# Four layers of masked Fourier mixing: the mask handed over turned and in planes, its product turned back by TensorE

## The diff under test

The host hands the mask over with s and t exchanged and with a plane of real and a plane of imaginary parts per row. The squares, their sum and the softmax then run without TensorE: logarithm and magnitudes read `qsum` in SBUF. VectorE multiplies raw mask and weights to `Et` (columns 0 to 255) and to the real part of `Ex` (the remaining columns of the rows that are needed); GpSimd makes the imaginary part of `Ex`. TensorE turns these products into PSUM, and VectorE copies them to `En`. The sum over j is formed by TensorE in the PSUM bank `YS`, with each product turned by `ident` and `turned`; `prod` gets a second buffer. `raw` has 7 buffers instead of 8, `wT` 3 instead of 4.

```diff
-RAW = 8
+RAW = 7
-AHEAD = 6
+AHEAD = 5
+MAIN = 2 * P
+def turned_planes(mask):
+    v = mask.view(np.float32).reshape(N, C, S, S, 2)
+    return np.ascontiguousarray(v.transpose(0, 1, 3, 4, 2)).reshape(N, C, S, 2 * S)
...
@@ scalar: log_magnitude
-                eng.wait_ge(qT_ready, t + 1)
-                wait(eng, Et_ready, past(t - 3))
-                eng.activation(wT[:, j % 4, :, :], QT[:, :, 0:S], ACT.Ln, bias=tiny2[:, 0:1]).then_inc(ln_done, 1)
+                eng.wait_ge(qsum_ready, t + 1)
+                if t >= 3:
+                    eng.wait_ge(Et_ready, past(t - 2))
+                    eng.wait_ge(Ex_ready, t - 2)
+                eng.activation(wT[:, t % 3, :, :], qsum[:, j % 2, :, :], ACT.Ln, bias=tiny2[:, 0:1]).then_inc(ln_done, 1)
@@ gpsimd
-                v = squares[:, :, :].rearrange("p m (t r) -> p m t r", r=2)
-                eng.tensor_tensor(qsum[:, j % 2, :, :], v[:, :, :, 0], v[:, :, :, 1], ALU.add).then_inc(qsum_ready, 1)
+                eng.tensor_tensor(qsum[:, j % 2, :, :], squares[:, :, 0, :], squares[:, :, 1, :], ALU.add).then_inc(qsum_ready, 1)
-            def sum_over_j(t, j, it, par):
-                eng.wait_ge(prod_ready, past(t + 1))
-                eng.wait_ge(acc_done, past(adds(it) + j - 1))
-                a = acc[:, par, :, :]
-                eng.tensor_tensor(a, a, prod[:, :, :], ALU.add).then_inc(acc_done, 1)
+            def rest_of_mask(t):
+                eng.wait_ge(w_ready, t + 1)
+                wait(eng, im_psum, t - 1)
+                eng.tensor_tensor(Ex[:, t % 2, 1, :, :], raw[:, t % RAW, 0:2, 1, MAIN:S], wT[:, t % 3, 0:2, MAIN:S],
+                                  ALU.mult).then_inc(Ex_ready, 1)
@@ tensor: transpose_squares, transpose_weights and transpose_raw go
+            def turn_mask(t, j):
+                eng.wait_ge(Et_ready, past(t + 1))
+                eng.wait_ge(Ex_ready, t + 1)
+                for ri in range(2):
+                    wait(eng, (En_re_ready, En_ready)[ri], t)
+                    for m in range(SCH):
+                        for k, n in ((0, P), (1, REST)):
+                            of = Et[0:n, ETSLOT[j % N], ri, k, m * P:(m + 1) * P] if m < 2 else Ex[0:n, t % 2, ri, k, :]
+                            a = 1024 * ri + m * SLOT + k * P
+                            last = turn(RE_IM[:, a:a + n], of)
+                    last.then_inc((re_psum, im_psum)[ri], 1)
+            def add_product(t):
+                eng.wait_ge(prod_ready, past(t + 1))
+                if t % N == 0:
+                    eng.matmul(YS[:, 0:2 * P], ident, zeros[:, :], start=True, stop=False)
+                for k, n in ((0, P), (1, REST)):
+                    for v, to in enumerate((ident, con("turned", ALLP))):
+                        last = eng.matmul(YS[0:n, k * P:(k + 1) * P], prod[:, t % 2, v, k * P:k * P + n], to,
+                                          start=False, stop=False)
+                if t % N == N - 1:
+                    last = eng.matmul(YS[:, 0:2 * P], ident, zeros[:, :], start=False, stop=True)
+                last.then_inc(acc_done, 1)
@@ vector
-                    eng.tensor_tensor_reduce(expT[:, j % 2, k, :], QT[:, k, 0:S], wT[:, j % 4, k, :], 1.0, 0.0,
+                    eng.tensor_tensor_reduce(expT[:, j % 2, k, :], qsum[:, j % 2, k, :], wT[:, t % 3, k, :], 1.0, 0.0,
                                              ALU.mult, ALU.max, kmax[:, j % 4, k:k + 1]).then_inc(kmax_done, 1)
-            def mask_natural(t, j, pieces):
+            def mask_natural(t, j):
-                eng.scalar_tensor_tensor(En[:, j % 2, 0, :, :], v[:, :, 0:HALF, 0], TINY, WN, ALU.add, ALU.mult)
-                eng.tensor_tensor(En[:, j % 2, 1, :, :], v[:, :, 0:HALF, 1], WN, ALU.mult).then_inc(En_ready, 1)
+                eng.tensor_copy(En[:, j % 2, 0, :, :], RE).then_inc(En_re_ready, 1)
+                eng.wait_ge(im_psum, t + 1)
+                eng.tensor_copy(En[:, j % 2, 1, :, :], IM).then_inc(En_ready, 1)
-            def mask_transposed_re(t, j, made):
-                eng.scalar_tensor_tensor(Et[:, ETSLOT[j % N], 0, :, :], RE, TINY, w, ALU.add, ALU.mult).then_inc(made, 1)
-            def mask_transposed_im(t, j, made):
-                eng.tensor_tensor(Et[:, ETSLOT[j % N], 1, :, :], IM, w, ALU.mult).then_inc(made, 1)
+            def mask_turned(t, j, halves):
+                eng.wait_ge(w_ready, t + 1)
+                wait(eng, tm_psum, past(halves))
+                wait(eng, im_psum, t - 1)
+                r, w, at = raw[:, t % RAW, :, :, :], wT[:, t % 3, :, :], ETSLOT[j % N]
+                eng.scalar_tensor_tensor(Et[:, at, 0, :, :], r[:, :, 0, 0:MAIN], TINY, w[:, :, 0:MAIN], ALU.add, ALU.mult)
+                eng.scalar_tensor_tensor(Ex[:, t % 2, 0, :, :], r[:, 0:2, 0, MAIN:S], TINY, w[:, 0:2, MAIN:S], ALU.add, ALU.mult)
+                eng.tensor_tensor(Et[:, at, 1, :, :], r[:, :, 1, 0:MAIN], w[:, :, 0:MAIN], ALU.mult).then_inc(Et_ready, 1)
...
```

More of the change, by code:

```diff
@@ L51 @@
 TMCOLS = 32
-ADDS = N - 1
 ETSLOT = (0, 1, 2, 3, 4, 1, 2, 3)
@@ L120, in sem @@
             return ctx.enter_context(nc.semaphore(name))
-        raw = sb("raw", P, RAW, SCH, 2 * S)
-        squares = sb("squares", P, SCH, 2 * S)
+        raw = sb("raw", P, RAW, SCH, 2, S)
+        squares = sb("squares", P, SCH, 2, S)
         qsum = sb("qsum", P, 2, SCH, S)
-        wT = sb("wT", P, 4, SCH, S)
+        wT = sb("wT", P, 3, SCH, S)
         expT = sb("expT", P, 2, SCH, S)
@@ L131, in smear_layers @@
         En = sb("En", P, 2, 2, SCH, HALF)
-        Et = sb("Et", P, TMJ + 1, 2, SCH, HALF)
+        Et = sb("Et", P, TMJ + 1, 2, SCH, MAIN)
+        Ex = sb("Ex", P, 2, 2, 2, S - MAIN)
         szT = sb("szT", P, SCH, N, 3 * B)
@@ L180, in smear_layers @@
         z_d = nc.dram_tensor("z_rows", (2, 2, 2, BI, HALF), F32, kind="Internal").ap()
-        QT = ps("QT", P, SCH, 512)
-        WR = ps("WR", P, 3 * 512)
+        TMB = ps("TMB", P, 512)
+        YS = ps("YS", P, 512)
+        RE_IM = ps("RE_IM", P, 4 * 512)
         IS = ps("IS", P, 2 * 512)
         SM = IS[:, 1024 - HALF:1024]
[L186 to L189, removed]
+        Z = IS[0:2 * 3 * B, 512:512 + HALF]
+        SUMS = YS[:, 2 * P:4 * P]
+        MEAN, VAR = IS[:, 0:G], IS[:, G:2 * G]
+        NB0 = 0
+        XI0 = NB0 + CP * N
+        NBJ0 = XI0 + CP
+        XJ0 = NBJ0 + CP * N
         def slots(bank, at, stride, count, size):
@@ L193, in slots @@
             return bass.AP(a.tensor, a.offset, [a.ap[0], (stride, count), (1, size)])
[L195 to L199, removed]
+        RE = slots(RE_IM, 0, SLOT, SCH, HALF)
+        IM = slots(RE_IM, 1024, SLOT, SCH, HALF)
         def con(name, rows):
@@ L230, in smear_layers @@
         z_laid = sem("z_laid")
-        im_taken = sem("im_taken")
-        last_psum = sem("last_psum")
         z_loaded = [sem(f"z_loaded{k}") for k in range(2)]
-        wr_ready = sem("wr_ready")
-        im_ready = sem("im_ready")
+        re_psum = sem("re_psum")
+        im_psum = sem("im_psum")
+        Ex_ready = sem("Ex_ready")
+        En_re_ready = sem("En_re_ready")
         En_ready = sem("En_ready")
-        Et_re_ready = sem("Et_re_ready")
         Et_ready = sem("Et_ready")
@@ L312, in lands, with slot @@
             return it * 2 + p // 2 + 1 - (it // C + 1 if p % 2 == 0 else 0)
-        def re_done(tiles):
-            return tiles - sum(l * C * N + 1 < tiles for l in range(LAYERS))
         from_one = (x_kept, y_psum, Et_ready, prod_ready, sig_psum, tm_copied, sm_psum, tm_psum, acc_done,
                     xT_psum, mixB_ready, Yt_ready, t1_psum, x_final, z_stored)
+        def slot(t):
+            return raw_loaded[t % RAW], 16 * (t // RAW + 1)
         def past(n):
@@ L344, in _, with load @@
         def _(eng):
-            def load(l, n, j):
-                eng.dma_start(raw[:, j % RAW, :, :],
-                              masks[l][j, n].rearrange("(m p) f -> p m f", p=P)).then_inc(raw_loaded[j % RAW], 16)
+            def load(t):
+                l, n, j = t // (C * N), t // N % C, t % N
+                eng.dma_start(raw[:, t % RAW, :, :, :].rearrange("p m r f -> p m (r f)"),
+                              masks[l][j, n].rearrange("(m p) f -> p m f", p=P)).then_inc(raw_loaded[t % RAW], 16)
             for s in from_one:
                 eng.sem_inc(s, 1)
-            load(0, 0, 0)
+            load(0)
             eng.dma_start(cst[:, :], const_d).then_inc(consts_loaded, 16)
@@ L379, in spread_z @@
                                   z_d[p % 2].rearrange("j r q t -> q j r t")).then_inc(z_loaded[p % 2], 16)
[L381 to L394, removed]
+            for t in range(TILES):
+                if t % 2 == 1 and (t - 1) % (C * N) > 0:
+                    spread_z(t // N, t % N // 2)
+                if t + RAW < TILES:
+                    eng.wait_ge(Et_ready, past(t + 1))
+                    eng.wait_ge(Ex_ready, t + 1)
+                    load(t + RAW)
             eng.wait_ge(x_final, past(C * LAYERS))
@@ L415, in take_squares @@
```

(121 more changed lines are left out.)

130 lines of the change are left out of this document (36 added, 94 removed).

## What the kernel has to compute

```python
def isoftmax(x, axis):
    soft = jax.nn.softmax(jnp.abs(x), axis=axis)
    return (soft * jnp.exp(1j * jnp.angle(x))).astype(x.dtype)

half = S // 2 + 1
sig = jnp.fft.fft(x, n=S, axis=-1)
mask = isoftmax(knowledge_mask, axis=-2)              # softmax of |mask| over s
prod = sig[:, :, None] * jnp.conj(sig)[:, None]
corr = jnp.mean(jnp.fft.irfft(prod[..., :half], n=S, axis=-1), axis=-1)
sm = jnp.einsum('bics,jcst->bijct', sig, mask)        # sums over s
colA = sig[:, None] * sm
tm = jnp.einsum('bjct,jcst->bjcs', sig, mask)         # sums over t
colB = sig[:, :, None] * tm[:, None]
smearA = jnp.fft.irfft(colA[..., :half], n=S, axis=-1)
smearB = jnp.fft.irfft(colB[..., :half], n=S, axis=-1)
entangled = jnp.cos(pol) * smearA + jnp.sin(pol) * smearB
mix = jnp.exp(-0.5 * jnp.square((corr - mean_i) / std_i))[..., None]
y = jnp.sum(mix * entangled + (1.0 - mix) * x[:, :, None], axis=2) / N
# per layer: x = x + conv(_gn(x)), _gn a group norm over 32 groups of S
```

## Where the time went without the edit

| what | value |
|---|---|
| time of the profiled execution | 2522.91 us (span 2521.1 us) |
| TensorE busy | 2344.1 us (93%) |
| ScalarE busy | 2258.7 us (90%) |
| VectorE busy | 2119.0 us (84%) |
| GpSimd busy | 2106.5 us (84%) |
| mean share of the DMA engines that the mask loads took | 66% |
| mean granted clock of TensorE | 0.987 |

### Its profile

One profiled execution on the slowest core, in us unless ns is written; L12 is line 12 of the kernel. 1 busy time (PEld: TensorE's weight loads), 2 busy tenths in 40 slices (PEclk: granted clock), 3 DMA queues, 4 the chain that ended last, 5 costly groups with the idle time before them and its releaser, 6 DMA issues.

```text
span 2521.1 us, 67542 instructions
## 1 busy us (share of the span) xinstructions
PE 2344.1 (93%) x24762; PEld 2212.8 (88%) x24762; DVE 2119.0 (84%) x5567; ACT 2258.7 (90%) x3440; POOL 2106.5 (84%) x1920
## 2 busy tenths in 40 slices
PE   3999999999899999999989999999998999999997
PEld 2898998989889989999988899989988989899896
DVE  5788888888788888888878888888887888888886
ACT  5899999999799999999969999999997999999993
POOL 3789899888588898889858889898985888889984
PEclk9999999999899999999989999999999999999999
DMA  6577676676467667767647667676774667667672
GB/s 219 169 226 215 214 233 217 212 233 208 160 196 227 219 212 231 224 206 234 214 147 219 214 219 218 222 223 207 230 218 151 213 218 228 213 216 228 213 221 53
DMA packets 286161, 525.87 MB, mean 209 GB/s; under 512 B 16777, under 2 KB 150281, under 8 KB 285705
## 3 DMA queue, kind: packets, MB, share of 16 engines
q1 hardware_dynamic: 285832, 521.55, 66.0%
HBM read 486.41 MB, written 35.07 MB: 207 GB/s over the span
## 4 chain that ended last, share of the span: by engine, by line
PE 58%; ACT 17%; DVE 9%; issue 9%; DMA 4%; POOL 2%; SPq 1%; DVEq 0%; ACTq 0%; POOLq 0%
PE IS L729 18%; PE WR L687 11%; PE QT L687 8%; PE IS L687 6%; PE WR L753 6%; ACT squares L418 5%; ACT wT L424 5%; ACT expT L435 4%; DVE expT L1008 4%; PE IS L849 3%; PE IS L878 2%; ACT wT L429 2%; DMA z_rows<-zrow 2%; DMA zspread<-z_rows 2%; PE IS L859 2%
## 5 line engine op out<-in xcount | busy, mean ns | idle before, releaser
L546 POOL TENSOR_TENSOR qsum<-squares 128x1152 f32<-128x1152 f32 x352 | 742.8, 2110 | 99.5 <-ACT squares L418 99.3
L418 ACT ACTIVATE squares<-raw 128x2304 f32<-128x2304 f32 x352 | 743.0, 2111 | 12.1 <-POOL qsum L546 12.1
L552 POOL TENSOR_TENSOR wT<-wT,expT 128x768 f32<-128x768 f32 x352 | 645.4, 1834 | 106.0 <-ACT expT L435 104.9
L435 ACT ACTIVATE expT<-expT,negk 128x384 f32<-128x384 f32 x1056 | 638.8, 609 | 44.7 <-DVE negk L1013 42.3
L1008 DVE CUSTOM_DVE_ANT_0 expT<-QT,wT 128x384 f32<-128x384 f32 x1056 | 529.5, 551 | 106.5 <-ACT wT L429 81.7
L424 ACT ACTIVATE wT<-QT,tiny 128x1152 f32<-128x1152 f32 x352 | 428.5, 1217 | 61.0 <-PE QT L687 58.5
L729 PE MATMUL IS<-En,sig_even 128*128 128x193 f32 x2304 | 424.7, 334 | 27.7 <-DVE prod L1057 26.9
L687 PE MATMUL QT<-cst,qsum 128*128 128x128 f32 x3168 | 412.0, 276 | 23.7 <-POOL qsum L546 17.0
L729 PEld LDWEIGHTS IS<-En,sig_even 128*128 128x128 f32 x2304 | 372.3, 190 | 55.4 <-issue 54.3
L429 ACT ACTIVATE wT<-wT 128x1152 f32<-128x1152 f32 x352 | 410.9, 1167 | 11.1
L687 PEld LDWEIGHTS QT<-cst,qsum 128*128 128x128 f32 x3168 | 361.0, 143 | 30.0 <-issue 17.6
(11 more groups left out here) (161 smaller groups left out, 3151.7 us busy)
## 6 DMA issues: line engine op xcount, KB each, us to landing
raw<-L_knowledge_mask SPq DMA_DIRECT2D x352, 1152.0 KB, 7.2
zspread<-z_rows SPq DMA_DIRECT2D x344, 193.0 KB, 3.4
z_rows<-zrow SPq DMA_DIRECT2D x344, 96.5 KB, 3.1
dft<-dft_table SPq DMA_DIRECT2D x1, 1152.0 KB, 16.4
xall<-x SPq DMA_DIRECT2D x1, 576.0 KB
out<-xall SPq DMA_DIRECT2D x1, 576.0 KB, 4.9
cst<-consts_table SPq DMA_DIRECT2D x1, 516.0 KB
xall<-x SPq DMA_DIRECT2D x1, 480.0 KB
```

Of the source, the lines that this page charges most:

```text
L418: eng.activation(squares[:, :, :], raw[:, j % RAW, :, :], ACT.Square).then_inc(squares_ready, 1)
L435: e = eng.activation(a, a, ACT.Exp, bias=negk[:, j % 4, k:k + 1], accum_out=zsum[:, j % 4, k:k + 1])
L546: eng.tensor_tensor(qsum[:, j % 2, :, :], v[:, :, :, 0], v[:, :, :, 1], ALU.add).then_inc(qsum_ready, 1)
L552: eng.tensor_tensor(w[:, 0:2, :], w[:, 0:2, :], e[:, 0:2, :], ALU.mult)
```

## A guess before measuring

Contention between VectorE and GpSimd was taken to bound the kernel: 4.0 + 5.5 us less about a tenth, 8.4 us per tile, times 352, plus some 90 us at the ends, gives 3050 us; range 2480 to 3250 us.

## Timing with the edit

The edit cost 50.7% of the run time.

The changed kernel takes 3819.95 us (median of 4 runs, 3815.88 to 3822.75); before it was 2534.81 us in the same comparison. The ratio is 1.5073, 95% interval 1.5045 to 1.5101: it became slower by half, far above the upper end of the forecast.

A forecast was written before the change was run, and what follows sets the result against it.

The forecast's parts named there:

- TensorE then no longer sets the pace: TensorE, busy 93% before: squares, weights and raw masks go, twelve product turns and four sums come, so it stops bounding.
- Two copies of the same 579 elements come, at about the same price: VectorE per tile: two copies cost about what mask operations of about 0.755 us did; with new products, +0.8 us.
- If they exclude each other for most of their length, 4.0 + 5.5 us less about a tenth is 8.4 us per tile: VectorE's two-SBUF-input operations (4.0 us) and GpSimd's work (5.5 us) nearly add up, to 8.4 us per tile.
- times 352, and some 90 us at the ends: Whole kernel: 8.4 us for each of 352 mask tiles, plus some 90 us at the ends, gives 3050 us.
- the way to the other side: VectorE and GpSimd overlap freely; VectorE's 2400 us sets the end, about 2470 us; faster was given 0.15.

## Afterwards

### Why the prediction was wrong in size and right in cause

The main cause of the measured outcome is that VectorE and GpSimd take turns. Six VectorE operations per tile (three magnitudes, three mask products) came to read two tensors from SBUF. While one of them runs, GpSimd's operations are held, and the other way round. With the same six operations reading one SBUF tensor, in the same order and of the same size, the kernel took 2692.92 us and not 3819.95: 1127 of the 1283 us lost. With one operand of the magnitudes moved from PSUM to SBUF in the kernel before, that kernel went from 2537.22 to 2829.66 us (one run).

The Trainium skill, "SBUF — State Buffer", section "Who interferes with whom", says that a VectorE instruction with two SBUF inputs contends with a GpSimd instruction that reads SBUF. The same section of the Trainium skill calls this contention an exclusive lock. The traces agree: operations of 0.52 us took up to 2.97 us, and a GpSimd addition of 2.63 us took 4.70 us while three VectorE products of together 2.1 us went first.

Point by point:

- "TensorE then no longer sets the pace": right. TensorE is busy 65% of the span. VectorE waited 16 us for the sums with the signal before its next product, and about 215 of 3817 us for TensorE in all.
- "Two copies of the same 579 elements come, at about the same price": right, 760 and 750 ns. The products alone, at their shortest in the changed kernel, cost what was estimated: 0.94 us for 768 elements and 0.41 us for 256.
- "If they exclude each other for most of their length, 4.0 + 5.5 us less about a tenth is 8.4 us per tile": here the forecast failed, by its size. That the two exclude each other was right, and so was the tenth. Wrong was to let a tile take only this sum. An ordinary step of the changed kernel, from one of GpSimd's additions of the squares to the next, takes 9.50 us. The shortest durations of VectorE's six operations make 3.8 us, those of GpSimd's five 6.0 us, together 9.9. In the ordinary step at least one of them is under way for 8.81 us, so they overlap by 1.07 us, about a tenth, in short pieces at the handovers. For the other 0.69 us neither runs: 0.53 us while VectorE forms the product with the mixing weight and a reciprocal that GpSimd waits for, and 0.15 us before the next addition. The forecast put that at nothing. Over the whole trace it is alike: one after the other, these operations and GpSimd's others would take some 3640 us; at least one of them was under way for 3295 us, and for 522 us none was. Of GpSimd's 6.0 us, 0.5 were missing as well: the addition of the squares, taken over at 2.11 us, needs 2.61 us once the two squares lie in planes and not side by side. With the squares put side by side again the changed kernel took 3631.76 us, 188 us less (one run).
- "times 352, and some 90 us at the ends": the second step that failed. The ends were right: the first addition starts at 23.7 us and the last 56.3 us before the end, 80 us together. But the mean time from one addition to the next is 10.65 us, 1.15 us above the ordinary step, because the steps that end a channel or begin a signal are longer, and they come in every channel. Over 351 steps that is some 400 us, and the forecast had nothing for it. The step's 1.1 us too little (9.50 against 8.4) makes nearly 390 us more. These two are the 770 us between forecast and measurement, but for some 20. The kernel before showed the long steps too: its ordinary steps are 5.6 to 6.4 us, and its mean from addition to addition is 7.0.
- "that the two overlap freely in steady state, and VectorE's own 2400 us sets the end, at about 2470 us", the way to the other side: too low as well. With VectorE's six operations replaced by ones that read a single SBUF tensor and multiply nothing, so without the collisions, the kernel still took 2692.92 us, 5.9% over the kernel before, although TensorE, ScalarE, VectorE and GpSimd had 2166, 2251, 2314 and 2263 us of work each. As far as that stand-in shows, the change would not have gained even then. The remainder lies in the channel-end and signal steps. Shortening GpSimd's addition there by 192 us in sum left the time at 2686.28 us, but made ScalarE's squares 83 us longer; the cause of the remainder stays open.

### What to carry to other kernels

Before work moves to VectorE beside a busy GpSimd, list for each VectorE operation how many of its tensors come from SBUF; where two do, add its time to GpSimd's instead of laying it beside; here about a tenth of the sum overlapped. Then add the operations of either engine for which the other has to wait. Operations with one operand in PSUM, or with a single tensor, stayed close to their shortest length here. A busy share does not show such a wait: compare the shortest duration of a line with its mean, and size a step by the mean over all tiles, since the special steps may carry a tenth or more of the time.

### What was not expected of the hardware

GpSimd's addition of 128 x 1152 elements takes 2110 ns on average when the two inputs are neighbours in one tile and 2613 ns at least when they are two planes of it; ScalarE's squares, written in pairs with a step, took 2316 ns on average where written plainly they took 2114.

TensorE's mean granted clock fell from 0.987, with TensorE busy 93% of the span, to 0.825 with it busy 65%, in bursts with idle stretches between them. Windows of the changed kernel, columns as the header line says:

```profile
core 0: us, PE busy (x) PEld busy (x) DVE busy (x) ACT busy (x) POOL busy (x), PEclk, DMA share, GB/s
...
1766.00:1768.30 2.30, 0.88 (x5) 0.91 (x6) 2.30 (x5) 0.99 (x1) 0.79 (x2) 0.50 0.08 11
1768.50:1772.00 3.50, 3.50 (x16) 3.50 (x15) 3.46 (x8) 1.77 (x6) 2.93 (x3) 0.50 0.97 290
1781.00:1790.00 9.00, 7.20 (x85) 6.13 (x86) 9.00 (x13) 4.55 (x5) 9.00 (x6) 1.00 0.50 117
```

After an idle stretch of 3.94 us before its turns at 1767.42, the clock stood at the lower of its two levels, 1.2 GHz (0.50), also through a fully busy stretch of 3.5 us; in the busier stretch later it stood at 2.4 GHz. The twelve products with the signal took 3.75 us at the lower level and some 2.2 us at the higher. It is not what made the kernel slow: VectorE waited 16 us in all for those sums, and with the collisions taken away the kernel took 1127 us less and the mean clock rose to 0.929 with nothing done for it. What the lower clock costs by itself was not measured.
